# Attention scores by quarter matmuls in fp32, with the work ordered by pairs of quads

## The chip, the cores and the metric

The kernel runs on one core of one Trainium2 chip. The metric is the device time of that core, in microseconds (us), from the start to the end of one execution. The engines are named as the profile names them: PE (matrix multiply), ACT, DVE and POOL (elementwise work), and SP, which here only issues transfers.

## The reference

An input `x` of 2048 blocks, each 64 x 128, goes through self-attention within its block, without a scale and with one head, and a residual projection is added:

```python
q = jnp.einsum('bmd,de->bme', x, Wq)
k = jnp.einsum('bmd,de->bme', x, Wk)
v = jnp.einsum('bmd,de->bme', x, Wv)
r = jnp.einsum('bmd,de->bme', x, Wr)
scores = jnp.einsum('bme,bne->bmn', q, k)
alphas = jax.nn.softmax(scores, axis=2)
new_e = jnp.einsum('bmn,bne->bme', alphas, v)
return jax.nn.relu(r + new_e)
```

All is fp32. `x` is read once (67 MB), and an output of the same size is written.

## The kernel before

**Tiling.** Two blocks of 64 rows stand on the 128 partitions, and are called a tile. Four tiles (8 blocks, 512 rows) make a **quad**; there are 256 quads (`QUADS`). Two quads make a **chunk**, the unit of loads and stores; there are 128. In this text a chunk is called a **pair**.

**Mathematics.** `scores = x Wq Wk^T x^T`, so the kernel forms `G = Wq Wk^T` once, and then `t = G^T x^T` for each quad (`project_t`, three matmuls of 512 columns into `t_ps`). Precision comes from a split: a value is held as a rounded part (`_hi`) and a rest (`_lo`), both of type fp32r, and a product is the sum of hi·hi, hi·lo and lo·hi. `x` must be transposed, which four strided loads and a 32 x 32 transpose on DVE do (`transpose_x`, `xt`); POOL splits it (`split_x`, `xt_hi` and `xt_lo`). `t` is split by ACT (`round_t`) and DVE (`rest_of_t`).

**The product.** For each of the 4 tiles of a quad, `product` runs three matmuls of 384 columns, with the tile's 128 columns of `x` as weights and `mv_hi` or `mv_lo` as the moving operand. Those 384 columns are the tile's own 128 columns of `t` (which give a 128 x 128 block of scores, of which only the two 64 x 64 blocks on the diagonal are wanted), then Wr (128) and Wv (128). The result of a tile is one PSUM bank of `prod`. ACT copies r and v out (`copy_prod`, twice in a quad) and the two diagonal blocks of scores (`copy_scores`).

**Softmax.** `maximum` (DVE), `shift` (POOL), `exponentials` (ACT), `sums` and `inverses` (DVE) and `normalise` (POOL) work on a quad at a time. PE transposes the probabilities of a pair (`transpose_p`), DVE copies them (`copy_pt`), and `attend` runs 16 matmuls in a pair on the four 64 x 64 quarters of the array. They are plain fp32, which the trace shows as two matmuls each, so 32 with 32 weight loads. Two of the four quarters need v of the other half of the partitions, which `swap_v` on SP moves by a transfer (`v_swapped`). DVE adds r (`add_residual`), ACT takes the maximum with zero (`rectify`), and SP stores.

**Order.** Each engine has its own list, written out by hand as a `step` for each quad i: it names what the engine does for quads i+3 to i-5. A loop of 8 quads (`U`) repeats it, with 16 quads ahead of the loop written out, and those behind it. Engines meet only by semaphores; each engine works strictly in the order of its list. Waits for `attend` stand ahead of the last matmul of the product (`await_attend`).

Of the kernel before, what the change touches and what calls it, by code (L numbers as in the profile page):

```python
# [6 lines left out]
def recommender_self_attention(  # L7
# [15 lines left out]

    fp32 = mybir.dt.float32
# [6 lines left out]
    P = 128  # L31
    T = 4
    QUADS = B * M // (P * T)
    C = 2
    CHUNKS = QUADS // C
    SLOTS = 4
    U = C * SLOTS
    SC, RC, VC = 0, P, 2 * P
    W3 = 3 * P
    S = 32  # L40
    Q = P // S
    XT_RING, EV_RING = 4, 8

    ROUND_A = 2
    ROUND_Z = (QUADS - 2) // U
# [4 lines left out]
    with ExitStack() as ctx:  # L50
# [11 lines left out]
        ident = sb("ident", [P, P])  # L62
        g_hi = sb("g_hi", [P, D], fp32r)
        g_lo = sb("g_lo", [P, D], fp32r)
        x_in = sb("x_in", [P, SLOTS, C * T * P])
        xt = sb("xt", [P, 2, T * P])
        xt_hi = sb("xt_hi", [P, XT_RING, T * P], fp32r)
        xt_lo = sb("xt_lo", [P, XT_RING, T * P], fp32r)
        mv_hi = sb("mv_hi", [P, 2, T, W3], fp32r)
        mv_lo = sb("mv_lo", [P, 2, T, W3], fp32r)  # L70
        ev = sb("ev", [P, EV_RING, 2, 2, 2, D])
        v_swapped = sb("v_swapped", [P, EV_RING, 2, D])
        scores = sb("scores", [P, 2, T, M])
        shifted = sb("shifted", [P, 2, T, M])
        probs = sb("probs", [P, 2, T, M])
        row_max = sb("row_max", [P, 2, T, 1])
        row_sum = sb("row_sum", [P, 2, T, 1])
        row_inv = sb("row_inv", [P, 2, T, 1])
        warm = sb("warm", [P, 1])
        p_norm = sb("p_norm", [P, 4, T, M])  # L80
        p_t = sb("p_t", [P, 2, C, 2, P])
        y_pre = sb("y_pre", [P, 2, 2, 2 * D])
        y_out = sb("y_out", [P, SLOTS, C, 2, 2, D])

        t_ps = ps("t_ps", [P, 512])
        prod = ps("prod", [P, T, 512])
        pt_ps = ps("pt_ps", [P, 512])
# [3 lines left out]
        rv_loaded = sem("rv_loaded")  # L91
        ident_ready = sem("ident_ready")
        zeros_ready = sem("zeros_ready")
# [7 lines left out]
        x_loaded = [sem(f"x_loaded_{s}") for s in range(SLOTS)]  # L101
        y_stored = [sem(f"y_stored_{s}") for s in range(SLOTS)]
# [5 lines left out]
        t_hi_ready = sem("t_hi_ready")  # L108
        t_lo_ready = sem("t_lo_ready")
        prod_ready = sem("prod_ready")  # L110
        prod_copied = sem("prod_copied")
        scores_copied = sem("scores_copied")
# [8 lines left out]
        v_moved = [sem(f"v_moved_{s}") for s in range(SLOTS)]  # L121
# [6 lines left out]
        def exists(j):  # L128
            return not isinstance(j, int) or 0 <= j < QUADS

        def past(j, n):
            return not isinstance(j, int) or j >= n

        def at(i, k, r, off):

            return i + off, k + (r + off) // U, (r + off) % U

        def run(engine, step, first, end):
            for i in range(first, ROUND_A * U):
                step(i, i // U, i % U)  # L140
            with engine.Fori(ROUND_A, ROUND_Z) as k:
                i = engine.snap(k * U)
                for r in range(U):
                    step(i + r, k, r)
            for i in range(ROUND_Z * U, end):
                step(i, i // U, i % U)

        @block.sync
        def _(sp):
            for n, w in enumerate((Wq, Wk)):  # L150
                sp.dma_start(w_in[:, n, :], w).then_inc(qk_loaded, 16)

            def load(c, s):

                for q in range(Q):
                    sp.dma_start(x_in[q * S:(q + 1) * S, s].rearrange("i (n j) -> i n j", j=S),
                                 x_blocks[c, q]).then_inc(x_loaded[s], 16)

            def store(c, j, s):
                sp.wait_ge(y_ready, j + C)  # L160
                sp.dma_start(out_chunks[c], y_out[:, s].rearrange("p c h e d -> p (c h e) d"))\
                  .then_inc(y_stored[s], 16)

            def reload(c, j, s):
                sp.wait_ge(xt_ready, j + C)
                load(c + SLOTS, s)

            def swap_v(j, r):


                sp.wait_ge(prod_copied, j * 2 + 2)
                quads = slice(r - 1, r + 1)
                for e in range(2):
                    sp.dma_start(v_swapped[e * M:(e + 1) * M, quads].rearrange("p c h d -> p c (h d)"),
                                 ev[(1 - e) * M:(2 - e) * M, quads, 1, e].rearrange("p c h d -> p c (h d)"))\
                      .then_inc(v_moved[r // C], 16)

            def step(i, k, r):
                if r % C == 0:
                    j, kj, rj = at(i, k, r, -6)  # L180
                    if exists(j):
                        store(kj * SLOTS + rj // C, j, rj // C)
                    if exists(i) and exists(i + U):
                        reload(k * SLOTS + r // C, i, r // C)
                elif exists(i):
                    swap_v(i, r)

            for c in range(SLOTS):
                load(c, c)
            run(sp, step, 0, QUADS + 6)  # L190
            for s in range(SLOTS):
                sp.wait_ge(y_stored[s], 16 * len(range(s, CHUNKS, SLOTS)))

# [290 lines left out]
```

## Time and profile before

| | |
|---|---|
| median of 3 runs | 975.73 us (975.2 to 976.33) |
| profiled execution, its time | 975.83 us |
| profiled execution, its span | 973.8 us |
| PE busy | 948.5 us, 97% |
| ACT, DVE, POOL busy | 826.5, 794.1, 778.3 us |
| granted clock of PE, mean | 0.994 |

The span is what the profile shows of the execution; the time has 2.0 us more around it. A busy share says that the engine had an instruction in it, not that it was at its peak. Starts of matmuls are recorded, their ends are modelled, so the rate of PE is read from start to start. On the other engines an instruction may also start before the end recorded for the one ahead of it.

### The profile page before, as it was taken

How to read it: one execution, taken by the hardware profiler on the slowest of the kernel's cores; microseconds unless marked ns; L12 is line 12 of the kernel's file. 1: busy time of each engine (PE TensorE's matmuls, PEld its weight loads, DVE VectorE, ACT ScalarE, POOL GpSimd, SP SyncE). 2: the span in 40 equal slices, each digit the busy share in tenths (PEclk: the TensorE clock that was granted, in tenths of full speed). 3: DMA queues.
4: the chain of work that ended last, by engine and by line, in shares of the span. 5: the costliest groups of instructions: out<-in, count | busy, mean ns of one | idle time of the engine just before them, and what ended most of it. 6: DMA issues, size and time to landing. Idle time of an engine off the chain costs nothing.

```text
span 973.8 us, 30197 instructions
## 1 busy us (share of the span) xinstructions
PE 948.5 (97%) x8452; PEld 827.3 (85%) x8452; DVE 794.1 (82%) x1669; ACT 826.5 (85%) x1796; POOL 778.3 (80%) x1031
## 2 busy tenths in 40 slices
PE   5999999999999999999999999999999999999995
PEld 4888888888888888888888888888888888888884
DVE  4788888888888888888888888888888888888885
ACT  3888888888888888888888888888888888888885
POOL 4888888888888888888888888888888888888883
PEclk9999999999999999999999999999999999999997
DMA  7698888888888888878888888888888888788854
GB/s 119 136 192 173 175 188 175 169 187 179 167 184 179 175 172 187 180 166 181 185 169 177 188 174 170 187 177 167 186 178 174 173 187 178 167 182 184 168 139 122
DMA packets 703057, 168.30 MB, mean 173 GB/s; under 512 B 538688, under 2 KB 703040, under 8 KB 703040
## 3 DMA queue, kind: packets, MB, share of 16 engines
q1 hardware_dynamic: 702752, 167.96, 82.5%
q8 instruction: 8, 0.13, 0.1%
q10 hardware_dynamic: 288, 0.13, 0.0%
q14 instruction: 9, 0.07, 0.0%
HBM read 67.37 MB, written 67.11 MB: 138 GB/s over the span
## 4 chain that ended last, share of the span: by engine, by line
PE 74%; POOL 8%; issue 7%; DVE 6%; ACT 4%; DMA 0%; POOLq 0%; DVEq 0%; ACTq 0%
PE prod L228 14%; PE prod L232 14%; PE prod L229 14%; PE att_ps L259 10%; PE t_ps L211 7%; PE pt_ps L241 6%; PE t_ps L212 5%; PE t_ps L213 5%; POOL xt_lo L433 2%; DVE xt L367 2%; POOL shifted L440 2%; POOL p_norm L447 2%; POOL xt_hi L431 2%; DVE row_sum L375 1%; ACT probs L320 1%
## 5 line engine op out<-in xcount | busy, mean ns | idle before, releaser
L433 POOL TENSOR_TENSOR xt_lo<-xt,xt_hi 128x512 fp32r<-128x512 f32 x256 | 331.8, 1296 | 20.5
L228 PE MATMUL prod<-mv_hi,xt_hi 128*128 128x384 f32 x1024 | 344.9, 337 | 0.6 <-ACT scores L314 0.6
L232 PE MATMUL prod<-mv_hi,xt_lo 128*128 128x384 f32 x1024 | 344.1, 336 | 0.0
L229 PE MATMUL prod<-mv_lo,xt_hi 128*128 128x384 f32 x1024 | 343.1, 335 | 0.0
L304 ACT COPY ev<-prod 128x512 f32<-128x512 f32 x512 | 300.2, 586 | 9.3 <-PE prod L232 2.1
L440 POOL TENSOR_TENSOR shifted<-scores,row_max 128x256 f32<-128x256 f32 x256 | 157.0, 613 | 147.3 <-DVE row_max L371 147.3
L314 ACT COPY scores<-prod 64x256 f32<-64x256 f32 x512 | 188.0, 367 | 84.1 <-PE prod L232 74.1
L393 DVE TENSOR_TENSOR y_pre<-att_ps,ev 128x512 f32<-128x512 f32 x256 | 175.2, 685 | 82.5 <-PE att_ps L259 82.5
L228 PEld LDWEIGHTS prod<-mv_hi,xt_hi 128*128 128x128 f32 x1024 | 192.6, 188 | 22.5 <-issue 10.3
L359 DVE TENSOR_TENSOR mv_lo<-t_ps,mv_hi 128x512 fp32r<-128x512 f32 x256 | 176.9, 691 | 27.9 <-ACT mv_hi L297 27.0
L229 PEld LDWEIGHTS prod<-mv_lo,xt_hi 128*128 128x128 f32 x1024 | 192.6, 188 | 7.5
L232 PEld LDWEIGHTS prod<-mv_hi,xt_lo 128*128 128x128 f32 x1024 | 192.5, 188 | 0.0
L367 DVE STREAM_TRANSPOSE xt<-x_in 128x512 f32<-128x512 f32 x256 | 179.5, 702 | 0.0
L297 ACT CAST mv_hi<-t_ps 128x512 fp32r<-128x512 f32 x256 | 149.5, 584 | 33.2 <-PE t_ps L213 32.8
L326 ACT ACTIVATE y_out<-y_pre 128x512 f32<-128x512 f32 x256 | 163.5, 639 | 5.2 <-DVE y_pre L393 5.2
L431 POOL CAST xt_hi<-xt 128x512 fp32r<-128x512 f32 x256 | 156.6, 612 | 10.1 <-DVE xt L367 10.1
L447 POOL TENSOR_TENSOR p_norm<-probs,row_inv 128x256 f32<-128x256 f32 x256 | 157.5, 615 | 7.2 <-DVE row_inv L381 7.2
L375 DVE TENSOR_REDUCE row_sum<-probs 128x4 f32<-128x256 f32 x256 | 107.2, 419 | 44.0 <-ACT probs L320 43.6
L259 PE MATMUL att_ps<-ev,p_t 64*64 64x128 f32 x2048 | 140.5, 277 | 1.6 <-DVE p_t L387 1.6
L259 PE MATMUL att_ps<-v_swapped,p_t 64*64 64x128 f32 x2048 | 140.5, 277 | 0.0
L259 PEld LDWEIGHTS att_ps<-ev,p_t 64*64 64x64 f32 x2048 | 109.4, 133 | 33.7 <-issue 31.5
L211 PE MATMUL t_ps<-xt_hi,g_hi 128*128 128x512 f32 x256 | 125.5, 490 | 6.2 <-POOL xt_lo L433 4.7
(30 smaller groups left out, 943.2 us busy)
## 6 DMA issues: line engine op xcount, KB each, us to landing
x_in<-in_r_x_dram SPq DMA_DIRECT2D x512, 128.0 KB, 3.2
out_dram<-y_out SPq DMA_DIRECT2D x128, 512.0 KB, 3.2
v_swapped<-ev SPq DMA_DIRECT2D x256, 128.0 KB, 2.4
w_in<-in_L_rec_Wq_dram SPq DMA_DIRECT2D x1, 64.0 KB, 2.1
w_in<-in_L_rec_Wr_dram ACTq DMA_DIRECT2D x1, 64.0 KB, 2.3
w_in<-in_L_rec_Wv_dram ACTq DMA_DIRECT2D x1, 64.0 KB, 3.0
w_in<-in_L_rec_Wk_dram SPq DMA_DIRECT2D x1, 64.0 KB, 2.8
```

What stands on the lines that cost most here:

```text
L211: pe.matmul(t_ps[:], g_hi[:], xh, start=True, stop=False)
L228: pe.matmul(o, xh, mv_hi[:, r % 2, t], start=True, stop=False)
L229: pe.matmul(o, xh, mv_lo[:, r % 2, t], start=False, stop=False)
L232: last = pe.matmul(o, xl, mv_hi[:, r % 2, t], start=False, stop=True)
L259: last = pe.matmul(att_ps[b * M:(b + 1) * M, e, q, h * D:(h + 1) * D], p_t[half, r // C % 2, q, h, b * M:(b + 1) * M], v, start=True, stop ...
L304: act.copy(ev[:, r % EV_RING, :, :, pair].rearrange("p v e d -> p e v d"), prod[:, 2 * pair:2 * pair + 2, RC:W3].rearrange("p e (v d) -> p ...
L314: act.copy(scores[rows, r % 2], prod[rows, :, b * M:(b + 1) * M]).then_inc(scores_copied, 1)
L359: dve.tensor_tensor(mv_lo[:, r % 2, :, SC:SC + P], t_ps[:].rearrange("p (t c) -> p t c", t=T), mv_hi[:, r % 2, :, SC:SC + P], ALU.subtract ...
L367: dve.transpose(xt[:, r % 2], x_in[:, r // C, r % C * T * P:(r % C + 1) * T * P]).then_inc(xt_ready, 1)
L433: pool.tensor_tensor(xt_lo[:, r % XT_RING], xt[:, r % 2], xt_hi[:, r % XT_RING], ALU.subtract).then_inc(xt_lo_ready, 1)
L440: pool.tensor_tensor(shifted[:, r % 2], scores[:, r % 2], row_max[:, r % 2].broadcast_to([P, T, M]), ALU.subtract).then_inc(shift_ready, 1)
L447: pool.tensor_tensor(p_norm[:, r % 4], probs[:, r % 2], row_inv[:, r % 2].broadcast_to([P, T, M]), ALU.mult).then_inc(p_ready, 1)
```

## The change

The scores leave `product`. What each part does now:

- **PE.** `product` multiplies only by `w_hi` and `w_lo` (Wr and Wv, 256 columns), two tiles to a PSUM bank, so `prod` has 2 banks instead of 4. `score` computes the scores of a whole pair from `xt` and `t_sb`, both fp32 and not split: each tile takes 4 matmuls of 64 x 64 x 64, one on each quarter of the array. Quarters a = 0 and a = 1 are the two halves of the contraction over 128, which land in two different banks of `s_ps`. That is 32 matmuls in a pair.
- **ACT.** `copy_t` copies t unrounded (`t_sb`), `copy_s` copies the second half of the scores of a pair, and `round_x` rounds x (before on POOL). `exponentials` takes a pair in one instruction, and `copy_scores` is gone.
- **DVE.** `add_scores` adds the two halves. `rest_of_t` is gone. `maximum`, `sums` and `inverses` take a pair in one instruction.
- **POOL.** It keeps `rest_of_x`, `shift` and `normalise`.
- **Order.** The unit of every list is a pair n; the loop holds 4 pairs. PE runs `score` of pair n+1 and then `attend` of pair n-1 at the end of its step. The rings of `x_in`, `xt`, `xt_hi`, `xt_lo`, `ev` and `y_out` hold 4 pairs each.
- **The start.** The first quad is loaded in smaller transfers from two queues, PE multiplies zeros ahead of the first real work (`keep_warm`), and DVE computes the first `xt_lo`. Of pair 0, the product of its first quad runs one step earlier.

Its core as a diff (the functions of before are printed above; the new order of ACT and DVE stands below it):

```diff
+            def product(n, r, c, quarters=None):
+                for h in range(2):
+                    if past(n, 1) or c:
+                        pe.wait_ge(prod_copied, (n * C + c) * 2 + h - 1)
+                    elif h == 0:
+                        pe.wait_ge(w_lo_ready, 1)
+                    for e in range(2):
+                        t = 2 * h + e
+                        xh, xl = xt_hi[:, r, c, t * P:(t + 1) * P], xt_lo[:, r, c, t * P:(t + 1) * P]
+                        pe.matmul(prod[:, h, e], xh, w_hi[:], start=True, stop=False)
+                        pe.matmul(prod[:, h, e], xh, w_lo[:], start=False, stop=False)
+                        if quarters and t == T - 1:
+                            quarters()
+                        last = pe.matmul(prod[:, h, e], xl, w_hi[:], start=False, stop=True)
+                    last.then_inc(prod_ready, 1)
+            def await_score(n):
+                pe.wait_ge(t_copied, n * C + C)
+                if past(n, 1):
+                    pe.wait_ge(scores_added, n)
...
+            def score(r):
+                for c in range(C):
+                    for t in range(T):
+                        for a, b in QUARTERS:
+                            d, rows = slice(a * M, (a + 1) * M), slice(t * P + b * M, t * P + (b + 1) * M)
+                            last = pe.matmul(s_ps[b * M:(b + 1) * M, a, c, t * M:(t + 1) * M],
+                                             xt[d, r, c, rows], t_sb[d, r % 2, c, rows], start=True, stop=True)
+                            if c == 1 and t == T - 1:
+                                last.then_inc(s_ready, 1)
...
+            def step(n, k, r):
+                scored, attended = exists(n + 1), exists(n - 1)
+                def await_quarters():
+                    if scored:
+                        await_score(n + 1)
+                    if attended:
+                        await_attend(*at(n, k, r, -1))
+                if scored:
+                    project_t(n + 1, (r + 1) % R, 0)
+                if exists(n) and past(n, 1):
+                    product(n, r, 0)
+                elif not past(n, 0):
+                    product(0, 0, 0)
                 if attended:
-                    transpose_p(c, rj)
-                if exists(i + 1):
-                    project_t(i + 1, (r + 1) % U)
-                if exists(i):
-                    product(i, r, 0)
-                    product(i, r, 1, (c, kj, rj) if attended else None)
-                elif attended:
-                    await_attend(c, kj, rj)
+                    transpose_p(n - 1, (r - 1) % R)
+                if scored:
+                    project_t(n + 1, (r + 1) % R, 1)
+                if exists(n):
+                    product(n, r, 1, await_quarters)
+                else:
+                    await_quarters()
+                if scored:
+                    score((r + 1) % R)
                 if attended:
-                    attend(rj)
-
-            run(pe, step, -1, QUADS + 3)
+                    attend((r - 1) % R)
+            run(pe, step, -1, PAIRS + 1)
...
+            def round_x(n, r, c):
+                act.wait_ge(xt_ready, n * C + c + 1)
+                if past(n, R):
+                    act.wait_ge(prod_ready, ((n - R) * C + c) * 2 + 2)
+                act.copy(xt_hi[:, r, c], xt[:, r, c]).then_inc(xt_hi_ready, 1)
...
+            def copy_t(n, r, c):
+                act.wait_ge(t_ready, n * C + c + 1)
+                if past(n, 2):
+                    act.wait_ge(s_ready, n * 4 - 4)
+                act.copy(t_sb[:, r % 2, c], t_ps[:]).then_inc(t_copied, 1)
...
+            def copy_s(n, r):
+                act.wait_ge(s_ready, n * 4 + 4)
+                if past(n, 2):
+                    act.wait_ge(scores_added, n - 1)
+                act.copy(s_half[:, r % 2], s_ps[:, 1]).then_inc(s_copied, 1)
...
+            def add_scores(n, r):
+                dve.wait_ge(s_copied, n + 1)
+                if past(n, 2):
+                    dve.wait_ge(shift_ready, n - 1)
+                dve.tensor_tensor(scores[:, r % 2].rearrange("p c t m -> p (c t m)"),
+                                  s_ps[:, 0].rearrange("p c m -> p (c m)"), s_half[:, r % 2].rearrange("p c m -> p (c m)"),
+                                  ALU.add).then_inc(scores_added, 1)
...
+            def rest_of_x(n, r, c):
+                pool.wait_ge(xt_hi_ready, n * C + c + 1)
+                pool.tensor_tensor(xt_lo[:, r, c], xt[:, r, c], xt_hi[:, r, c], ALU.subtract).then_inc(xt_lo_ready, 1)
```

PE, around the stage on the quarters in the middle of the program. `att_ps<-ev,p_t` and `att_ps<-v_swapped,p_t` are `attend`, `s_ps<-t_sb,xt` is `score`, a number such as 64x128 is the size of the moving operand, and x2 that two such stand in a row. Before:

```order
L229 MATMUL prod<-mv_lo,xt_hi 128x384
L232 MATMUL prod<-mv_hi,xt_lo 128x384 [waits y_added,v_moved_1,pt_copied]
L259 MATMUL att_ps<-ev,p_t 64x128 x2
L259 MATMUL att_ps<-v_swapped,p_t 64x128 x2
...
L259 MATMUL att_ps<-v_swapped,p_t 64x128 x2
L211 MATMUL t_ps<-xt_hi,g_hi 128x512 [waits t_lo_ready,xt_lo_ready]
L212 MATMUL t_ps<-xt_hi,g_lo 128x512
```

After the change:

```order
L239 MATMUL prod<-w_hi,xt_hi 128x256
L240 MATMUL prod<-w_lo,xt_hi 128x256
L244 MATMUL prod<-w_hi,xt_lo 128x256 [waits v_moved_0,pt_copied,y_added,scores_added,t_copied]
L257 MATMUL s_ps<-t_sb,xt 64x64 x32
L274 MATMUL att_ps<-ev,p_t 64x128 x2
L274 MATMUL att_ps<-v_swapped,p_t 64x128 x2
...
L274 MATMUL att_ps<-v_swapped,p_t 64x128 x2
L226 MATMUL t_ps<-xt_hi,g_hi 128x512 [waits t_copied,xt_lo_ready]
L227 MATMUL t_ps<-xt_hi,g_lo 128x512
```

The 32 score matmuls stand between the product and the attention, once in a pair, and the last matmul of the product carries five waits where it had three. The products themselves have 256 columns where they had 384.

DVE, one step of a quad before, in the middle of the program (`mv_lo` is `rest_of_t`; the scores of a quad are copied by ACT, and DVE's part of them is `row_max`):

```order
L387 COPY p_t<-pt_ps 128x512 [waits att_ready]
...
L375 TENSOR_REDUCE row_sum<-probs 128x4 [waits exp_ready]
...
L381 RECIPROCAL row_inv<-row_sum 128x4 [waits p_ready]
...
L359 TENSOR_TENSOR mv_lo<-t_ps,mv_hi 128x4x128 [waits t_hi_ready]
L367 STREAM_TRANSPOSE xt<-x_in 128x512 [waits xt_lo_ready]
...
L371 TENSOR_REDUCE row_max<-scores 128x4 [waits scores_copied]
...
L393 TENSOR_TENSOR y_pre<-att_ps,ev 128x512 [waits y_ready]
```

One step of a pair after:

```order
L423 TENSOR_TENSOR scores<-s_ps,s_half 128x512 [waits shift_ready,s_copied]
L429 TENSOR_REDUCE row_max<-scores 128x8 [waits scores_added]
...
L417 STREAM_TRANSPOSE xt<-x_in 128x512 [waits s_ready]
...
L417 STREAM_TRANSPOSE xt<-x_in 128x512 [waits s_ready,xt_lo_ready]
L451 TENSOR_TENSOR y_pre<-att_ps,ev 128x512 [waits y_ready,att_ready] x2
...
L445 COPY p_t<-pt_ps 128x512 [waits att_ready]
L433 TENSOR_REDUCE row_sum<-probs 128x8 [waits exp_ready]
L439 RECIPROCAL row_inv<-row_sum 128x8 [waits p_ready,sum_ready]
```

The copy of the transposed probabilities, for which PE's five waits ask, stood first in DVE's list. Now it stands behind the sum of the scores, the maximum, two transposes of x and two residuals. (The row of `y_pre` stands for both quads of the pair.)

ACT, one step of a pair after the change (lines that only move registers are left out; they hold some of the waits):

```order
L342 COPY t_sb<-t_ps 128x512 [waits s_ready]
L336 CAST xt_hi<-xt 128x512 [waits prod_ready,xt_ready]
L348 COPY ev<-prod 128x2x2x128 [waits y_added,prod_ready]
L355 ACTIVATE probs<-shifted 128x512 [waits p_ready,shift_ready]
L348 COPY ev<-prod 128x2x2x128 [waits prod_ready]
L342 COPY t_sb<-t_ps 128x512 [waits s_ready,t_ready]
L336 CAST xt_hi<-xt 128x512 [waits prod_ready,xt_ready]
L348 COPY ev<-prod 128x2x2x128 [waits y_added,prod_ready]
L348 COPY ev<-prod 128x2x2x128 [waits prod_ready]
L361 COPY s_half<-s_ps 128x512 [waits scores_added,s_ready]
L367 ACTIVATE y_out<-y_pre 128x2x2x128 [waits y_stored_0]
```

The exponentials now stand between two copies of the product, so the second of them waits behind whatever the exponentials wait for. The copy of the scores is the last but two of the step (a second `y_out` follows).

## Rows read from the trace of the kernel before

**Rows 1.** The page: busy time of PE, and the main transfer queue.

```profile
PE 948.5 (97%) x8452; PEld 827.3 (85%) x8452; DVE 794.1 (82%) x1669; ACT 826.5 (85%) x1796; POOL 778.3 (80%) x1031
...
q1 hardware_dynamic: 702752, 167.96, 82.5%
```

**Rows 2.** The chain that ended last, in order of time (start, us, what).

```profile
32.28 1.03 PE att_ps L259 x32
...
940.78 1.03 PE att_ps L259 x32
```

**Rows 3.** Timeline of PE over one pair (start us, us, engine, line, op, out<-in).

```profile
499.42 0.34 PE L228 MATMUL prod<-mv_hi,xt_hi 128*128 128x384 f32 x1
...
501.50 0.60 PE L241 MATMUL pt_ps<-ident,p_norm 128*128 128x128 f32 x4
...
501.86 0.48 PE L211 MATMUL t_ps<-xt_hi,g_hi 128*128 128x512 f32 x1
...
502.64 0.37 PE L228 MATMUL prod<-mv_hi,xt_hi 128*128 128x384 f32 x1
...
504.61 0.34 PE L232 MATMUL prod<-mv_hi,xt_lo 128*128 128x384 f32 x1
...
504.88 0.33 PE L259 MATMUL att_ps<-ev,p_t 64*64 64x128 f32 x2
...
505.92 0.50 PE L211 MATMUL t_ps<-xt_hi,g_hi 128*128 128x512 f32 x1
```

**Rows 4.** Timeline of `attend` on the quarters: weight loads (PEld) and matmuls.

```profile
497.58 0.14 PEld L259 LDWEIGHTS att_ps<-ev,p_t 64*64 64x64 f32 x2 [0.25 <-issue]
...
497.63 0.14 PEld L259 LDWEIGHTS att_ps<-ev,p_t 64*64 64x64 f32 x2
...
497.74 0.28 PE L259 MATMUL att_ps<-ev,p_t 64*64 64x128 f32 x2
...
497.75 0.28 PE L259 MATMUL att_ps<-v_swapped,p_t 64*64 64x128 f32 x2
...
497.85 0.28 PE L259 MATMUL att_ps<-ev,p_t 64*64 64x128 f32 x2
```

**Rows 5.** Groups by line, weight loads: count | busy us, mean ns of one | idle before.

```profile
L228 PEld LDWEIGHTS prod<-mv_hi,xt_hi 128*128 128x128 f32 x1024 | 192.6, 188 | 22.5 <-issue 10.3
...
L259 PEld LDWEIGHTS att_ps<-ev,p_t 64*64 64x64 f32 x2048 | 109.4, 133 | 33.7 <-issue 31.5 <-DVE p_t L387 2.2
```

**Rows 6.** ACT: two rows of the timeline, then groups by line.

```profile
499.69 0.59 ACT L297 CAST mv_hi<-t_ps 128x512 fp32r<-128x512 f32 x1 [0.32 <-PE t_ps L213]
...
500.18 0.63 ACT L326 ACTIVATE y_out<-y_pre 128x512 f32<-128x512 f32 x1
...
L304 ACT COPY ev<-prod 128x512 f32<-128x512 f32 x512 | 300.2, 586 | 9.3 <-PE prod L232 2.1 <-issue 0.2
...
L320 ACT ACTIVATE probs<-shifted 128x256 f32<-128x256 f32 x256 | 107.7, 421 | 7.8 <-POOL shifted L440 7.0
...
L326 ACT ACTIVATE y_out<-y_pre 128x512 f32<-128x512 f32 x256 | 163.5, 639 | 5.2 <-DVE y_pre L393 5.2
```

**Rows 7.** DVE: two rows of the timeline, then groups by line.

```profile
500.31 0.69 DVE L359 TENSOR_TENSOR mv_lo<-t_ps,mv_hi 128x512 fp32r<-128x512 f32 x1 [0.25 <-ACT mv_hi L297]
...
500.92 0.70 DVE L367 STREAM_TRANSPOSE xt<-x_in 128x512 f32<-128x512 f32 x1
...
L393 DVE TENSOR_TENSOR y_pre<-att_ps,ev 128x512 f32<-128x512 f32 x256 | 175.2, 685 | 82.5 <-PE att_ps L259 82.5
...
L371 DVE TENSOR_REDUCE row_max<-scores 128x4 f32<-128x256 f32 x256 | 96.6, 377 | 0.0
```

**Rows 8.** POOL: its longest group by line.

```profile
L433 POOL TENSOR_TENSOR xt_lo<-xt,xt_hi 128x512 fp32r<-128x512 f32 x256 | 331.8, 1296 | 20.5
```

**Rows 9.** Timeline of PE: the first projection, and the last stage on the quarters.

```profile
10.68 0.79 PE L211 MATMUL t_ps<-xt_hi,g_hi 128*128 128x512 f32 x1 [4.70 <-POOL xt_lo L433]
...
966.25 0.48 PE L259 MATMUL att_ps<-ev,p_t 64*64 64x128 f32 x2 [0.78 <-DVE p_t L387]
```

More of the change, by code:

```diff
@@ L70, in recommender_self_attention @@
[L70 to L80, printed above, removed]
@@ L138, in run @@
         def run(engine, step, first, end):
-            for i in range(first, ROUND_A * U):
-                step(i, i // U, i % U)
+            for n in range(first, ROUND_A * R):
+                step(n, n // R, n % R)
             with engine.Fori(ROUND_A, ROUND_Z) as k:
[L142 to L146, printed above, removed]
+                n = engine.snap(k * R)
+                for r in range(R):
+                    step(n + r, k, r)
@@ L178, in step @@
[L178 to L190, printed above, removed]
@@ L194, in _, with keep_warm @@
+            load_quad(0, range(2), x_first)
+            load_quad(1, range(Q), x_loaded[0])
+            for n in range(1, R):
+                load(n, n)
+            run(sp, step, -2, PAIRS + 2)
+            for s in range(R):
+                sp.wait_ge(y_stored[s], 16 * len(range(s, PAIRS, R)))
         @block.tensor
         def _(pe):
+            def keep_warm(n):
+                for _ in range(n):
+                    pe.matmul(att_ps[:, 0, 0, 0:P], warm[:], warm[:], start=True, stop=True)
@@ new lines, in await_attend, with attend @@
+            def await_attend(n, k, r):
+                pe.wait_ge(pt_copied, n + 1)
+                pe.wait_ge(v_moved[r], k * 32 + 32)
+                if past(n, 1):
+                    pe.wait_ge(y_added, n * C)
+            def attend(r):
+                for c in range(C):
+                    for h in range(2):
+                        for e, b in QUARTERS:
+                            half = slice(e * M, (e + 1) * M)
+                            v = ev[half, r, c, 1, e, h] if e == b else v_swapped[half, r, c, h]
+                            last = pe.matmul(att_ps[b * M:(b + 1) * M, e, c, h * D:(h + 1) * D],
+                                             p_t[half, r % 2, c, h, b * M:(b + 1) * M], v, start=True, stop=True)
+                            if c == 1 and h == 1:
+                                last.then_inc(att_ready, 1)
@@ new lines, in copy_prod, with exponentials @@
+            def copy_prod(n, r, c, h):
+                act.wait_ge(prod_ready, (n * C + c) * 2 + h + 1)
+                if h == 0 and past(n, R):
+                    act.wait_ge(y_added, (n - R) * C + c + 1)
+                act.copy(ev[:, r, c, :, :, h].rearrange("p v e d -> p e v d"),
+                         prod[:, h].rearrange("p e (v d) -> p e v d", v=2)).then_inc(prod_copied, 1)
+            def exponentials(n, r):
+                act.wait_ge(shift_ready, n + 1)
+                if past(n, 2):
+                    act.wait_ge(p_ready, n - 1)
+                act.activation(probs[:, r % 2], shifted[:, r % 2], ACT.Exp).then_inc(exp_ready, 1)
```

461 lines of the change are left out of this document (220 added, 241 removed).

## The prediction

> **What bounds the kernel now.** I read the page first. PE is busy for 948.5 us, 97% of the span; no other engine is above 85% [rows 1]. A busy PE need not be the bound, so the chain of waits comes next. It passes through `attend` in every pair: its start stands at 32.28 us for pair 0 and at 940.78 us, 123 pairs later [rows 2]. That is 908.5 / 123 = **7.386 us a pair**, and 128 of them are 945.4 us. What is left of the 973.8 us, 28.4 us, is start and drain.
>
> Then the timeline of PE over one pair shows whether PE has room. One pair runs from the product at 499.42 us to the next such product, and its stages follow one another from start to start: a product of a quad 501.50 - 499.42 = 2.08; four transposes 0.36; a projection 502.64 - 501.86 = 0.78; the second product 504.88 - 502.64 = 2.24; `attend` 505.92 - 504.88 = 1.04; and a second projection [rows 3], for which I take 0.80. The sum is 7.30 us, so PE issues back to back and waits for only 0.09 us of the mean pair. PE's own work is the bound. The reader is to see that 12 matmuls of 384 columns take 2.08 us, 0.173 each, and that the second product takes 0.16 more than that: the last of its matmuls starts at 504.61, and the quarters only 0.27 later [rows 3]. Most of it is the price of going over to the quarters.
>
> **The change on PE.** *Product.* 24 matmuls a pair go from 384 to 256 columns. In proportion that is 0.173 x 256 / 384 = 0.116 us each, 24 x 0.116 = 2.78 instead of 4.16: **-1.38 us**. The trace has no such matmul with its own weight load. From below the bound is 256 columns at 2.4 GHz, 0.107 (-0.2 more in the pair). From above it is the weight load: if that took its recorded 0.188 [rows 5], nothing would be saved. I take 0.116, since that recorded length is mostly delay: 64 columns of weights take 133 ns and 128 take 188 [rows 5], so 64 more columns cost 55 ns, and a load of 128 holds its place for about 0.11.
>
> *Scores.* 32 fp32 matmuls of 64 columns are 64 recorded matmuls with 64 weight loads, if they split as those of `attend` do. `attend` has 32 of them, of 128 columns, and starts four, one on each quarter, every 0.11 us (497.74 to 497.85) [rows 4]. That is 27.5 ns each, and eight such groups are 0.88 of its 1.04 us; the rest is entering and leaving. With half the columns the array needs half the time, 64 x 13.8 ns = 0.88 us; that is the lower bound. The upper one is the rate of instructions in `attend`, 64 x 27.5 ns = 1.76 us, if it is the feeding of instructions and not the array that sets that rate. Two things speak for the lower end: the matmuls of two quarters start within 0.01 us of each other (497.74 and 497.75), and the second weight load of a quarter starts 0.05 us behind the first, while the matmuls wait for 0.11 [rows 4]. Against it: a weight load of 64 columns (55 ns, above) is now as long as the matmul over it (0.055), and 192 instructions come in a row where there were 64. I take **+1.10 us**.
>
> *The rest.* Projections, transposes and `attend` stay. The switch to the quarters is paid once, as `attend` follows `score` directly. So PE's pair is 7.30 - 1.38 + 1.10 = **7.02 us**.
>
> **The change on the other engines.** They must fit in 7.02. On ACT an instruction starts before the end recorded for the one ahead: 500.18 - 499.69 = 0.49 for a copy of 0.59 [rows 6], an overlap of 0.10. A pair now has nine copies of 512 elements (two `copy_t`, two `round_x`, four `copy_prod`, `copy_s`) at 0.586 - 0.10, two `rectify` at 0.639 - 0.10 and one exponential of 512. That one isn't in the trace; between 0.421 and twice that I take 0.63 - 0.10 [rows 6]. The sum is 4.37 + 1.08 + 0.53 = 6.0 us. It fits, with 1 us left. DVE: overlap 0.08 (500.92 - 500.31 for 0.69) [rows 7]. Sum of scores 0.69, maximum 0.65 (below 2 x 0.377), two transposes 0.70, two residuals 0.685, `copy_pt` as long as a residual, sums as a maximum, and a reciprocal that I put at 0.2 (fewer elements than a maximum of 0.377): 5.65 - 8 x 0.08 = 5.0. POOL loses `split_x`'s rounding and keeps two `xt_lo` at 1.296 [rows 8] and four operations of half the elements, at half the length 0.65: 5.2. Transfers are the same bytes in as many issues; at 82.5% of 7.386 a pair they need some 6.2 us [rows 1].
>
> Then the loops of waits. PE's last matmul of the product waits for `pt_copied`, so behind that wait stand `score`, `attend` and the next projection. From the end of `score`: `copy_s` 0.59, then DVE's sum 0.69, maximum 0.65, transposes 1.40, residuals 1.37, `copy_pt` 0.69, back to the last matmul 0.12, the switch 0.16 and `score` 1.10: 6.77 at full lengths, 6.3 with the overlaps, and some 0.05 for each of five handovers: 6.5. A second loop goes through ACT: `copy_s` 0.59, sum 0.69, maximum 0.65, `shift` of two quads 1.3, exponentials 0.63, the `copy_prod` behind them 0.59, half a product 0.70, the switch 0.16, `score` 1.10: 6.41, with seven handovers 6.76. Both are below 7.02, the second by 0.3 only. Handovers of 0.05 are my estimate.
>
> **Start and drain.** Before, the first projection starts at 10.68 us, and from the last stage on the quarters (966.25) to the end are 7.5 us [rows 9]. The smaller first load and the work that DVE takes over should bring the first projection 3 to 4 us forward, and matmuls ahead of it may find PE's clock up earlier. Against it the drain has to swap v, attend and store one pair in a row. I take 28.4 - 5 = 23.5 us (20 to 28).
>
> **Sum.** 128 x 7.02 + 23.5 = 922.1 us of span; with the 2.0 us around it (975.83 - 973.8) **924 us**. The profiled execution stands within 0.1 us of the median.
>
> **Rivals.**
>
> *The score matmuls run at the rate of the array* (0.88): 7.30 - 1.38 + 0.88 = 6.80, 870.4 + 25.5 = 896 us. For it are the starts 0.01 apart. Against it, the loads that no longer hide. Chance 0.20.
>
> *The waits decide.* If the second loop is 0.15 to 0.35 us longer than PE (exponentials late, `copy_prod` behind them late, the product with its two banks waits), the pair takes 7.15 to 7.40: 941 to 973 us. For it: the slack is only 0.3, and `prod` has two banks in place of four. Against it: every length above is from a row. Chance 0.15.
>
> *The score matmuls are slow, and the kernel is slower.* One mechanism: small matmuls on the quarters can't be fed faster than those of `attend`. Then 1.76 stands for 1.10, the pair is 7.68, and the time 983 + 25.5 = 1009 us. It decides from 1.50 us a pair, 23 ns for each recorded matmul (7.42 us a pair gives 975.8). Nothing in the trace runs faster than 27.5 ns, which speaks for it. Chance 0.22.
>
> The Trainium skill, "TensorE: Matmul & The Clock Gate", section "Wait — 56ns, not 53.3ns?", says that matmuls never start less than about 25 ns apart, however small they are. By that the score would take 64 x 25 ns = 1.6 us, an estimate from the page, the pair 7.52 and the time 988 us. The starts 0.01 us apart on two quarters are against reading it so [rows 4], so I give such a floor 0.08 of the 0.22; no row here shows a long run of matmuls this small.
>
> *The product doesn't shrink*, as weight loads set its pace: 7.02 + 1.38 = 8.40, 1101 us. The 55 ns for 64 columns [rows 5] speak against it. Chance 0.05.
>
> **How the numbers follow.** The forecast, 909 to 940 us, has 0.35; the rivals 0.20 (below 909), 0.15, 0.22 and 0.05; no change that can be told has 0.03. 0.2% is about what a measurement of this kernel can tell from none. Faster: 0.35 + 0.20 + 0.15 = 0.70, same 0.03, slower 0.27. The range 893 to 1010 leaves out the product's rival, what is slower than 27.5 ns a matmul, and a score at the array's rate together with a shorter product or start, some 0.18 in all. The forecast's own range is 909 to 940.
>
> **What would show it.** Starts of matmuls of 256 columns 0.116 us apart; `score` 1.1 us from its first to the first of `attend`; starts of `attend` 7.0 us apart from pair to pair; idle time of PE before the last matmul of the product, or the product's first of a bank, near nothing (the waits' rival is where it isn't); ACT busy for some 6 us a pair. The forecast is wrong above all if `score` is outside 0.9 to 1.3 us.

## The result: 33 us faster, and 19 us above the forecast

The changed kernel takes **942.84 us** (median of 4 runs, 940.75 to 943.33), the kernel before 976.03 (975.2 to 976.67) on the same chip. The ratio is 0.9656, with an interval of 0.964 to 0.9673. The sign was right and the time lies in the range of 893 to 1010, but not in the forecast's own band of 909 to 940: it is that of the rival "the waits decide" (941 to 973).

The page of the changed kernel, lines that answer to [rows 1]:

```profile
span 938.9 us, 44442 instructions
...
PE 919.6 (98%) x16664; PEld 814.0 (87%) x16664; DVE 661.6 (70%) x1155; ACT 811.5 (86%) x1541; POOL 627.1 (67%) x774
...
q1 hardware_dynamic: 701616, 167.76, 84.4%
```

PE shows 98%, yet it is no longer bound by its own work. The starts of `score` in the chain that ended last (start, us, what) answer to [rows 2]:

```profile
470.22 1.09 PE s_ps L257 x64
...
477.54 1.09 PE s_ps L257 x64
...
484.75 1.09 PE s_ps L257 x64
...
491.81 1.09 PE s_ps L257 x64
...
498.87 1.09 PE s_ps L257 x64
```

The pairs take 7.32, 7.21, 7.06 and 7.06 us, 28.65 for the four of a loop round, so 7.16 in the mean, where it was 7.386. 128 x 0.23 = 29 us of the gain are that. Most of the rest is the start: the first projection stands at 7.49 us, where it stood at 10.68 [rows 9], 3.2 us earlier.

```profile
7.49 0.50 PE L226 MATMUL t_ps<-xt_hi,g_hi 128*128 128x512 f32 x1 [0.99 <-DVE xt_lo L458]
```

PE's timeline over the pair that begins at 498.80 answers to [rows 3]:

```profile
498.80 1.16 PE L257 MATMUL s_ps<-t_sb,xt 64*64 64x64 f32 x64
499.78 0.28 PE L274 MATMUL att_ps<-ev,p_t 64*64 64x128 f32 x2
...
500.85 0.50 PE L226 MATMUL t_ps<-xt_hi,g_hi 128*128 128x512 f32 x1
...
501.67 0.28 PE L239 MATMUL prod<-w_hi,xt_hi 128*128 128x256 f32 x1
...
503.09 0.60 PE L285 MATMUL pt_ps<-ident,p_norm 128*128 128x128 f32 x4
504.23 0.29 PE L239 MATMUL prod<-w_hi,xt_hi 128*128 128x256 f32 x1
...
504.83 0.28 PE L244 MATMUL prod<-w_hi,xt_lo 128*128 128x256 f32 x1
505.15 0.38 PE L239 MATMUL prod<-w_hi,xt_hi 128*128 128x256 f32 x1
505.37 0.28 PE L240 MATMUL prod<-w_lo,xt_hi 128*128 128x256 f32 x1
...
506.12 1.16 PE L257 MATMUL s_ps<-t_sb,xt 64*64 64x64 f32 x64
```

The reader is to see two things. The new sizes are near what was worked out: 12 product matmuls in 503.09 - 501.67 = 1.42 us, 0.118 each, and `score` in 499.78 - 498.80 = 0.98. And the second product takes 506.12 - 504.23 = 1.89 us, though the first takes 1.42. It stands still in its middle, at the first matmul of its second bank: 504.83 to 505.15, and 0.22 more to the next, where 0.12 each is usual. That matmul waits for `copy_prod` of the bank. The busy share hides this: a matmul is recorded as 0.28 us long where the next one starts after 0.12, so of a distance of 0.32 only 0.04 counts as idle. The waits of the engines over the whole span (in total, times, longest) say how often:

```profile
ACT xt_hi L336 <- DVE xt L417: 55.6, 129, 1.3
...
PEld prod L239 <- ACT ev L348: 34.3, 170, 1.2
```

Why is that copy late? ACT, DVE, POOL and PE in the timeline of one 7.06 us pair:

```profile
484.68 1.16 PE L257 MATMUL s_ps<-t_sb,xt 64*64 64x64 f32 x64
...
485.98 0.59 ACT L361 COPY s_half<-s_ps 128x512 f32<-128x512 f32 x1 [0.34 <-PE s_ps L257]
...
486.60 0.69 DVE L423 TENSOR_TENSOR scores<-s_ps,s_half 128x512 f32<-128x512 f32 x1 [1.98 <-ACT s_half L361]
487.33 0.69 DVE L429 TENSOR_REDUCE row_max<-scores 128x8 f32<-128x512 f32 x1
...
487.93 1.30 DVE L417 STREAM_TRANSPOSE xt<-x_in 128x512 f32<-128x512 f32 x2
488.09 1.19 POOL L499 TENSOR_TENSOR shifted<-scores,row_max 128x256 f32<-128x256 f32 x2 [0.93 <-DVE row_max L429]
488.67 0.62 ACT L336 CAST xt_hi<-xt 128x512 fp32r<-128x512 f32 x1 [0.36 <-DVE xt L417]
...
489.19 0.58 ACT L348 COPY ev<-prod 128x512 f32<-128x512 f32 x1
...
489.67 0.64 ACT L355 ACTIVATE probs<-shifted 128x512 f32<-128x512 f32 x1
490.20 0.58 ACT L348 COPY ev<-prod 128x512 f32<-128x512 f32 x1
...
490.83 0.19 PEld L239 LDWEIGHTS prod<-w_hi,xt_hi 128*128 128x128 f32 x1 [0.15 <-ACT ev L348]
```

This is a closed loop. A length here is the distance from one start to the next. From the start of `score` (484.68): `copy_s` 1.30 later, DVE's sum 0.62, maximum 0.73, first transpose 0.60, ACT's `round_x` 0.74, `copy_prod` 0.52, exponentials 0.48, second `copy_prod` 0.53, PE's weight load 0.63, the next `score` (491.74) 0.91: 7.06 us, the pair's length. `round_x` stood idle for 0.36, as the transpose that it needs stands behind the sum and the maximum in DVE's list. POOL was done with `shift` at 488.09 + 1.19 = 489.28; the exponentials start at 489.67, held by `round_x` and the `copy_prod` ahead of them and not by their data.

So the theory (A): ACT's list waits for the transposes, and takes PE with it. The rivals: (B) PE's own work is the bound and the idle time in it is recovered elsewhere; (C) the loop through the scores and `shift`, with `round_x` only standing in its shade.

### The profile page after: what moved, and what is told of

It is laid out like the page before. It is cut to its first block, busy times and chain, and to the rows that moved or that the text cites. A ratio compares the mean times of both kernels' runs of the same rounds, so it can differ in the third digit from the quotient of the medians.

```text
span 938.9 us, 44442 instructions
## 1 busy us (share of the span) xinstructions
PE 919.6 (98%) x16664; PEld 814.0 (87%) x16664; DVE 661.6 (70%) x1155; ACT 811.5 (86%) x1541; POOL 627.1 (67%) x774
## 4 chain that ended last, share of the span: by engine, by line
PE 94%; issue 1%; ACT 1%; DMA 1%; POOL 1%; SPq 1%; DVE 1%; POOLq 0%; DVEq 0%; ACTq 0%
PE prod L239 16%; PE s_ps L257 15%; PE prod L244 13%; PE prod L240 12%; PE att_ps L274 12%; PE t_ps L226 9%; PE t_ps L228 6%; PE t_ps L227 6%; PE pt_ps L285 6%; DMA v_swapped<-ev 1%; POOL shifted L499 0%; SPq L165 0%; DMA x_in<-in_r_x_dram 0%; ACT ev L348 0%; ACT y_out L367 0%
## 5 line engine op out<-in xcount | busy, mean ns | idle before, releaser
L239 PE MATMUL prod<-w_hi,xt_hi 128*128 128x256 f32 x1024 | 302.9, 296 | 3.0 <-ACT ev L348 1.5
L244 PE MATMUL prod<-w_hi,xt_lo 128*128 128x256 f32 x1024 | 291.7, 285 | 1.8 <-DMA v_swapped<-ev 1.1
L240 PE MATMUL prod<-w_lo,xt_hi 128*128 128x256 f32 x1024 | 287.8, 281 | 0.0
L239 PEld LDWEIGHTS prod<-w_hi,xt_hi 128*128 128x128 f32 x1024 | 192.8, 188 | 48.5 <-ACT ev L348 34.3
L336 ACT CAST xt_hi<-xt 128x512 fp32r<-128x512 f32 x256 | 161.3, 630 | 55.6 <-DVE xt L417 55.6
L240 PEld LDWEIGHTS prod<-w_lo,xt_hi 128*128 128x128 f32 x1024 | 193.8, 189 | 5.7
L244 PEld LDWEIGHTS prod<-w_hi,xt_lo 128*128 128x128 f32 x1024 | 193.5, 189 | 2.6 <-issue 1.2
L342 ACT COPY t_sb<-t_ps 128x512 f32<-128x512 f32 x256 | 151.7, 592 | 16.2 <-PE t_ps L228 7.0
L257 PE MATMUL s_ps<-t_sb,xt 64*64 64x64 f32 x8192 | 148.7, 221 | 1.1 <-ACT t_sb L342 1.1
L257 PEld LDWEIGHTS s_ps<-t_sb,xt 64*64 64x64 f32 x8192 | 131.1, 134 | 18.3 <-ACT t_sb L342 1.5
```

What stands on the lines that cost most here:

```text
L239: pe.matmul(prod[:, h, e], xh, w_hi[:], start=True, stop=False)
L240: pe.matmul(prod[:, h, e], xh, w_lo[:], start=False, stop=False)
L244: last = pe.matmul(prod[:, h, e], xl, w_hi[:], start=False, stop=True)
L257: last = pe.matmul(s_ps[b * M:(b + 1) * M, a, c, t * M:(t + 1) * M], xt[d, r, c, rows], t_sb[d, r % 2, c, rows], start=True, stop=True)
L336: act.copy(xt_hi[:, r, c], xt[:, r, c]).then_inc(xt_hi_ready, 1)
L342: act.copy(t_sb[:, r % 2, c], t_ps[:]).then_inc(t_copied, 1)
```

## Experiments

**Take `round_x` out from ahead of the copy on ACT.** A `copy_prod` does not need the rounding. `round_x` still stands ahead of the exponentials; the copy now runs in the time in which it waited.

```diff
                     copy_t(n + 1, (r + 1) % R, 0)
-                if exists(n + 2):
-                    round_x(n + 2, (r + 2) % R, 0)
                 if exists(n) and past(n, 1):
...
                     copy_prod(0, 0, 0, 0)
+                if exists(n + 2):
+                    round_x(n + 2, (r + 2) % R, 0)
```

> Only ACT's list changes: copy_prod(n, 0, 0) stands ahead of round_x(n+2, 0). Theory A: PE waits 0.2 us in each pair for the second copy_prod because round_x ahead of it waits for DVE's transposes, which stand behind the sum and the maximum; the mean pair falls from 7.16 to 6.9 us, 910 us. Theory B, PE's own work is the bound: no change, 943. Theory C, the exponentials are held by shift on POOL, as in the prediction's second loop: no change either, since the exponentials keep their place, 943.

Measured 913.19 us (ratio to before 0.9366, 0.935 to 0.9381). Its waits:

```profile
ACT xt_hi L336 <- DVE xt L417: 3.8, 5, 1.3
...
PEld prod L239 <- ACT ev L348: 1.9, 2, 1.2
```

55.6 us of waiting on ACT and 34.3 on PE are gone, and with them 30 us of the time. By B and by C it would have stayed at 943.

**Put the transposes first on DVE.** The same wait, cut at its other end.

```diff
             def step(n, k, r):
-                if exists(n):
-                    add_scores(n, r)
-                    maximum(n, r)
                 if exists(n + 2):
...
                     transpose_x(*at(n, k, r, 2), 1)
+                if exists(n):
+                    add_scores(n, r)
+                    maximum(n, r)
```

> Only DVE's list changes: the two transposes of x stand ahead of the sum of the scores and the maximum, in the 1.9 us in which DVE waits for copy_s. Theory A: round_x finds its x ready, ACT is 0.4 us earlier, PE waits for nothing, the pair is 6.85 to 6.95 us, 900 to 915 us. Theory B: 943. Theory C: 943, since shift comes no earlier. A rival of its own: the transposes delay the sum where copy_s is early, 950.

Measured 910.04 us (0.9333, 0.9317 to 0.9349), 33 us below the changed kernel. Its chain shows starts of `score` 6.84, 7.03 and 6.83 us apart; the middle one is the pair in four that is longer:

```profile
475.97 1.09 PE s_ps L257 x64
...
482.81 1.09 PE s_ps L257 x64
...
489.84 1.09 PE s_ps L257 x64
...
496.67 1.09 PE s_ps L257 x64
```

Two edits on two engines that have only this wait in common give nearly the same, 30 and 33 us. The shorter pairs take 6.84 us in the run before this one as well, and so they do in the run with all three edits below: PE does not wait in them, and 6.84 is its own work: `score` 0.98, `attend` 0.98, projections 0.80 and 0.78, product 1.43, transposes 0.36, second product with the switch 1.50, 6.83 in all. In the changed kernel the second product takes 1.90, 1.88, 1.73 and 1.73 in the four pairs of a round, so 0.40, 0.38, 0.23 and 0.23 are lost in each.

**Take work from PE.** The product leaves out the term of w_lo and xt_hi (the low part of the weights is left out of the result). If PE is the bound (B), 8 x 0.118 = 0.94 us a pair, 120 us, must go.

```diff
                         pe.matmul(prod[:, h, e], xh, w_hi[:], start=True, stop=False)
-                        pe.matmul(prod[:, h, e], xh, w_lo[:], start=False, stop=False)
```

> Leaves out the product of hi x with lo W, one of the three products for r and v, so the output loses precision there: 8 of PE's 24 matmuls of 256 columns in a pair, 0.94 us. Theory A: the loop of waits holds only two of these eight (those behind the wait in the second quad), so the pair falls by 0.25 to 0.35 us, 900 to 912 us, and PE waits 0.8 us a pair. Theory B: it falls by 0.94 us, 822 us.

Measured 934.93 us (0.9585, 0.9569 to 0.9601): 8 us, and PE's share falls to 92%.

```profile
PE 854.5 (92%) x15640; PEld 694.1 (74%) x15640; DVE 661.6 (71%) x1155; ACT 811.1 (87%) x1541; POOL 625.2 (67%) x774
...
PEld prod L239 <- ACT ev L347: 141.1, 252, 1.8
```

B is refuted. The time that PE no longer needs turns into waiting for ACT, 141.1 us for 34.3. A's figure of 900 to 912 was too low too: two matmuls less inside the loop should have taken 0.24 us from every pair. The two shorter pairs of a round fell by 0.10 only, from 7.06 to 6.96, and the two longer ones (7.33 and 7.20) not at all. Behind the second `copy_prod` ACT's list has `copy_t`, for which the product's last matmul waits, and PE now comes to that wait early. ACT's timeline and PE's in a shorter pair:

```profile
515.88 0.58 ACT L347 COPY ev<-prod 128x512 f32<-128x512 f32 x1
516.35 0.60 ACT L341 COPY t_sb<-t_ps 128x512 f32<-128x512 f32 x1
...
517.00 0.19 PEld L243 LDWEIGHTS prod<-w_hi,xt_lo 128*128 128x128 f32 x1
```

`copy_t` ends at 516.95, and the last weight load of the product starts 0.05 us later. In the longer pairs the same load comes 0.21 to 0.23 us behind the copy's end, in this run and in the changed kernel alike. The trace names no releaser there, and what holds it for that time stays open.

**Both together**: the transposes first and two products (the same part left out). The edits are the two above.

> e2_transpose_first, and again without the product of hi x with lo W (so r and v lose precision). With the wait gone PE's own work should be the bound of e2 (pairs of 6.84 us where the loop's branch isn't near). If so, taking 0.94 us from PE now shortens the pair by at least half of that, until ACT (some 6.3 us busy a pair) or its chain of waits is the bound: 6.3 to 6.5 us, 835 to 860 us. If e2 was still held by waits, little changes: 900 to 910 us.

Measured 891.44 us (0.9135, 0.9111 to 0.9159), between what was expected of either case. The four pairs of a round take 7.02, 6.75, 6.60 and 6.60 us, though PE's work is now 5.9. POOL's and ACT's timeline in a pair of 6.60, and a row of the waits, show what holds:

```profile
498.54 1.19 POOL L498 TENSOR_TENSOR shifted<-scores,row_max 128x256 f32<-128x256 f32 x2 [0.77 <-DVE row_max L428]
...
499.17 0.59 ACT L347 COPY ev<-prod 128x512 f32<-128x512 f32 x1
...
499.76 0.63 ACT L354 ACTIVATE probs<-shifted 128x512 f32<-128x512 f32 x1
...
PEld prod L239 <- ACT ev L347: 74.0, 127, 1.8
```

The exponentials start 0.03 us behind the end of `shift` (498.54 + 1.19 = 499.73), and 0.59 behind the start of the copy ahead of them, where the changed kernel has 0.48. So they wait for `shift`. This is the loop C, which the prediction put at 6.76: it exists, and it takes 6.60 in the shortest pairs of this run. From the second `copy_prod` to `score` are 1.42 us here, since matmuls are left out, and 1.53 in the changed kernel; with all three matmuls the loop would take some 6.71, an estimate from these two. That is 0.13 below PE's 6.84, and so in the run with the transposes first it holds nothing in three pairs of four. In the changed kernel it is in the shade of A's.

**The rate of the score matmuls.** `score` is run twice in each pair, the second time over the same banks.

```diff
                 if scored:
+                    score((r + 1) % R, False)
                     score((r + 1) % R)
```

> PE computes every score twice. Price of 64 more quarter matmuls of 64 columns on the path: at the rate seen once in a pair, 15.3 ns each, 0.98 us a pair, 1068 us. If that rate holds only because the queue of instructions was filled ahead of the burst, the added 128 instructions are fed slower: at the rate of attend (27.5 ns) 1.76 us a pair, 1168 us. Below the array's rate (0.88, 1055 us) it can't be unless the waits swallow part.

Measured 1066.43 us (1.0933, 1.0914 to 1.0951), 123.6 above the changed kernel. That is 0.966 us a pair for 64 recorded matmuls, 15.1 ns each, against 27.5 for those of `attend` with 128 columns. The stage takes 1.91 us for 128 of them. So matmuls of 64 columns over four quarters follow one another at nearly the pace of the array (13.8 by [rows 4]), with a weight load for each. The Trainium skill, "TensorE: Matmul & The Clock Gate", section "Wait — 56ns, not 53.3ns?", has about 25 ns as the least distance between starts; by that rule, an estimate from the page, the 64 added ones would have cost 1.6 us a pair and not 0.97, and this run would stand some 80 us higher. It may hold on one quarter, which no run here shows; over four it does not.

**Other halves for the scores.** The whole contraction of 128 rows into 64 columns of the array, in one bank; DVE adds nothing up. It stands on the version with the transposes first. (Counts of the semaphores follow; they are left out here.)

```diff
-                        for a, b in QUARTERS:
-                            d, rows = slice(a * M, (a + 1) * M), slice(t * P + b * M, t * P + (b + 1) * M)
-                            last = pe.matmul(s_ps[b * M:(b + 1) * M, a, c, t * M:(t + 1) * M],
-                                             xt[d, r, c, rows], t_sb[d, r % 2, c, rows], start=True, stop=True)
+                        for b in range(2):
+                            rows = slice(t * P + b * M, t * P + (b + 1) * M)
+                            last = pe.matmul(s_ps[b * M:(b + 1) * M, 0, c, t * M:(t + 1) * M],
+                                             xt[:, r, c, rows], t_sb[:, r % 2, c, rows], start=True, stop=True)
```

> e2_transpose_first, with the scores over the whole contraction in one matmul on 128 rows and 64 columns of the array, so 32 recorded matmuls of 64 columns a pair instead of 64, one bank, no addition on DVE; ACT copies the scores once. The array's time is the same, 0.9 us a pair, if two halves of the columns run at once, plus one more switch of the array's division (0.1 to 0.2). DVE loses 0.7 us a pair, which is off the path in e2. So 905 to 925 us; if the two halves don't overlap, 0.9 us more a pair, 1025 us.

Measured 921.55 us (0.9445, 0.943 to 0.9461), 11.5 more than 910.04. PE's timeline:

```profile
503.63 1.15 PE L257 MATMUL s_ps<-t_sb,xt 128*64 128x64 f32 x32
504.72 0.33 PE L274 MATMUL att_ps<-ev,p_t 64*64 64x128 f32 x2
```

Half the instructions take 1.09 us in place of 0.98, and the first matmul of `attend` takes 0.33 where it took 0.28; I read that as the price of changing the array's division once more. DVE falls to 598.9 us busy. That shortens the loop through the scores, and gives back the loop's edge alone: all pairs of a round take 6.99 us, where the version it stands on has three of 6.84 and one of 7.02. PE's own work of 0.15 more in each pair outweighs it. The two halves and their sum are not what the change lost.

**Is it the start?** The ten matmuls over zeros that run ahead of the first projection are left out.

```diff
-            keep_warm(6)
...
-            keep_warm(4)
```

> The changed kernel without the ten matmuls of zeros at the start. If they bring PE's clock up sooner, the time without them is 1 to 2 us longer, 944 to 945 us, with the lower granted clock lasting further into the first projection and product. If the start waits for the loads and for ACT and DVE anyway, no change: 943.

Measured 941.85 us (0.9659, 0.9642 to 0.9675): no difference that can be told. Two rows of PE from the first product, with the zeros (the changed kernel) and then without them:

```profile
9.00 0.28 PE L240 MATMUL prod<-w_lo,xt_hi 128*128 128x256 f32 x1
9.11 0.28 PE L244 MATMUL prod<-w_hi,xt_lo 128*128 128x256 f32 x1
```

```profile
9.49 0.41 PE L238 MATMUL prod<-w_lo,xt_hi 128*128 128x256 f32 x1
9.70 0.41 PE L242 MATMUL prod<-w_hi,xt_lo 128*128 128x256 f32 x1
```

The zeros do what they are for: without them the first product's matmuls start 0.21 us apart in place of 0.12, and 256 columns in 0.213 us are 1.2 a nanosecond, the lower of the two levels of PE's clock. (The granted clock of this stretch reads 1.00 in both runs, so it is the distance of the starts that tells.) Without the zeros the first `score` comes 1.1 us later, at 13.35 for 12.25. But the third `score` starts at 26.6 us in this run and at 26.7 in the changed kernel, so that time is waited for anyway. What is left for the start's gain are the smaller first transfers and the work that DVE took over, which were not tried apart.

**The loop's edge.** The two longer pairs of a round (7.32 and 7.21) lie where the engines go from one round of four pairs to the next; 28 rounds by 0.41 us are 11.5. First, rounds of eight pairs on all engines.

```diff
-            with engine.Fori(ROUND_A, ROUND_Z) as k:
-                n = engine.snap(k * R)
-                for r in range(R):
-                    step(n + r, k, r)
+            with engine.Fori(ROUND_A // 2, ROUND_Z // 2) as kk:
+                k = engine.snap(kk * 2)
+                n = engine.snap(kk * (2 * R))
+                for r in range(2 * R):
+                    step(n + r, k + r // R, r % R)
```

> The changed kernel with 8 pairs in the loop instead of 4, so 14 branches instead of 28; nothing else moves. In the changed kernel two of four pairs take 0.41 us more than the other two, together. If that is the branch of the loop, half of 28 x 0.41 us goes: 937 us. If it is a rhythm of the rings of four or of the transfers, it stays: 943 us. If the longer code of PE has to be fetched again in each round, it is slower: 960 us.

Measured 1063.26 us (1.0903, 1.0884 to 1.0921). The page, the waits and the longest pieces of the chain:

```profile
q8 instruction: 168, 2.75, 1.2%
...
PE t_ps L227 <- issue: 105.4, 13, 8.7
...
194.41 8.66 issue
```

In 13 places, one for each round after the first, PE stands still for 7.1 to 8.7 us with nothing to wait for, and the queue of instructions moves 2.75 MB, where the changed kernel moves 0.34. PE's loop body is twice as long, and these bytes are the ground for saying that it is fetched anew in each round. So PE keeps its rounds of four, and only the others get eight (an argument `long=False` for PE in `run`):

> The changed kernel; PE's loop stays at 4 pairs, those of ACT, DVE, POOL and SP hold 8 (only PE's code got too long in e7). If the 0.41 us that each round of four pairs loses comes from branches of ACT or DVE, half of it goes: 937 us. If PE's own branch costs it: 943 us. If a longer list of one of them has to be fetched again too: 960 us or more.

Measured 938.17 us (0.961, 0.9595 to 0.9625), 4.7 less than the changed kernel. Half of the branches of ACT, DVE, POOL and SP are gone, and with them 4.7 of the at most 11.5 / 2 = 5.8 us. The trace agrees: where all engines branch, the two longer pairs still take 7.33 and 7.20 us, and where PE branches alone 7.14 and 7.15. So 0.24 of the 0.41 us belong to the other engines, and 0.17 remain. Which of the four it is wasn't tried apart.

**All three**: `round_x` later, transposes first, rounds of eight for all but PE.

> The changed kernel with e1, e2 and e9 together: PE's pair is 6.84 us, fewer branches add less, and round_x and the transposes are both out of the way: 900 to 908 us, against 910 for e2 alone. If e1 behind e2 delays xt_hi and so POOL's xt_lo, no better than e2.

Measured **907.57 us** (5 runs, 905.28 to 909.16; 0.9302, 0.929 to 0.9315), the fastest that computes the whole reference, 35 below the changed kernel. By the ratios that is 0.3% below the transposes alone (0.9317 to 0.9349), so the other two edits add little once the wait is gone.

**Only the narrower product.** The kernel before, its products of 256 columns (the columns of the scores are left out, so its result lacks them).

```diff
-                    pe.matmul(o, xh, mv_hi[:, r % 2, t], start=True, stop=False)
-                    pe.matmul(o, xh, mv_lo[:, r % 2, t], start=False, stop=False)
+                    pe.matmul(o, xh, mv_hi[:, r % 2, t, RC:W3], start=True, stop=False)
+                    pe.matmul(o, xh, mv_lo[:, r % 2, t, RC:W3], start=False, stop=False)
```

> The kernel before, with products of 256 columns instead of 384: the columns that give the scores are left out, and the copies of the scores take columns of r instead, so the output is not the reference's. It is the first term of the sum alone, 24 x (0.173 - 0.118) = 1.32 us less for PE in a pair. If the old order can use it, the pair falls from 7.39 to the 6.4 us that ACT is busy, 850 us; if its waits (p_norm, the copies of a quad, POOL busy 5.94 us) hold it, 6.8 to 7.1, 900 to 935 us.

Measured 926.46 us (0.9492, 0.9477 to 0.9506).

```profile
PE 791.0 (86%) x8452; PEld 689.2 (75%) x8452; DVE 800.5 (87%) x1669; ACT 817.3 (88%) x1796; POOL 777.5 (84%) x1031
...
PEld pt_ps L241 <- POOL p_norm L447: 141.1, 128, 2.9
```

The old order gives back only 50 us of the 169 us (128 x 1.32) that PE saves; the transposes of the probabilities now wait for `p_norm` in every pair. So the narrower product alone, at 926, was faster than the whole change at 943, but it has no scores; whatever would compute them comes on top.

## Why the prediction missed its band

*What bounds the kernel before*: right as far as it went. PE waited for little. But the next bound was near: with 1.32 us less for PE (the last run above) the pair fell by 0.39 only.

*The product* (0.116 us a matmul, -1.38 a pair): right, 0.118. The weight loads did not hold it up.

*The scores* (1.10 us): right mechanism, the size was 0.12 too high; 0.98 is nearer the array's rate (0.88). The rate of `attend`, 27.5 ns, was no limit of feeding.

*PE's pair* (7.02): 6.84 where PE does not wait. 0.12 is the score, and some 0.06 is that `attend` gives way to the projection after 0.98 us where 1.04 stood in the sum. Going over to the quarters costs 0.08 where nothing waits (1.51 for the second product, 1.43 for the first), half of the 0.16 that was read for it; the 0.118 of a matmul takes that back.

*The loops of waits* is **the step that failed**. The second loop was put at 6.76 us, "below 7.02", and the idle time of PE at "near nothing". The chain of data was priced well in sum: 6.71 by the estimate from the run with both edits. Its terms were not, and cancelled: `copy_s` starts 1.30 us behind the start of `score`, 0.32 more than the 0.98 that `score` takes, where a handover was put at 0.05, and against that `score` is 0.12 shorter and the exponentials give way to the copy after 0.54. What it left out was ACT's list itself. Ahead of the exponentials and the second `copy_prod` stand `round_x` and a `copy_prod`, and `round_x` has a wait of its own, for a transpose that the change put behind the sum and the maximum on DVE. Through them the loop takes 7.06, and up to 7.33 at the loop's edge. The rows of both lists stood in the order of the change ahead of the prediction. That the forecast's wide range, 893 to 1010, holds the measured time is no merit of this step.

*The rival "the waits decide"* gave the right time (7.15 to 7.40 a pair; 7.16 measured) and the right place: the copy behind the exponentials is late, and the product waits for it at its second bank. What makes it late is another loop than it named: not the scores' way through `shift`, but `round_x` and the transpose ahead of it. It had 0.15.

*ACT for 6 us a pair*: 811.5 / 128 = 6.3. The copies take 594 ns, as was read; the overlap of 0.10 does not occur behind a wait.

*A slip in the rivals' sums*: a pair of 7.42 us gives 975.3 and not 975.8; nothing hangs on it.

*Start and drain* (23.5): right. 112 pairs at 7.16 and 16 at 7.06 are 914.9 us, and 938.9 - 914.9 = 24.0.

**Sum.** The forecast missed by +18.8 us. In the span it is 938.9 - 922.1 = +16.8: the waits +39 (112 pairs by 7.16 - 6.84, 16 by 7.06 - 6.84; in it are 0.09 us in each round, by which the projection behind `attend` is later in the round's first pair), PE's own work 128 x -0.18 = -23, start and drain +0.5. The other 2 us are that the median stands 2.1 above the profiled execution (940.75). Two errors of opposite sign made the forecast look nearer than its steps were: with PE's 6.84 and no wait the span would be 875.5 + 24 = 899.5; that of the best version is 903.5.

## What to carry to other kernels

A loop of waits goes through the lists of the engines, not only through the data. For each link, look at every instruction that stands ahead of it in its engine's list, and ask what *that* one waits for; an instruction that nobody is in a hurry for (`round_x`, two pairs ahead of its use) can hold the whole kernel when its input has been moved. When PE gets faster by 5%, look for the loops that lie within 5% below it, and reorder them in the same change. 98% busy did not mean bound by PE, as the recorded lengths of matmuls reach over short waits; the test was to take work away from it.

## What the runs showed of the hardware

- 64 recorded fp32 matmuls of 64x64 by 64 columns over the four quarters take 0.97 to 0.98 us, 15 ns each, with as many weight loads, in a long run too (128 in 1.91 us).
- A PE loop body of eight pairs costs a standstill of 7.1 to 8.7 us in each round (13 of them, 2.75 MB of instructions); one of four pairs has none. In the changed kernel the first projection of a round comes 1.08 us behind the start of `attend` in place of 0.99; in the versions with the transposes first and with other halves it does not, so the branch alone does not explain it.
- A weight load that comes late costs twice: 0.20 us for the wait, and 0.10 more before the next matmul (504.83, 505.15, 505.37 above); in the pairs with the shortest wait 0.10 and 0.11. I read the second part as the lead that the loads have lost.
